# Shared expert of layer 0 moved from the expert stage into the routing stage, and a wide block table

## The diff under test

The shared expert leaves the expert stage, which runs 72 blocks instead of 104. It is computed in `route0` for blocks of 512 tokens in plain f32, with its weights as the standing operand of the first product (512 tokens as columns), and its second product is summed in PSUM on the first output projection. The routing stage gets a new order of work, constants loaded from ScalarE's queue, and one PSUM bank for the router's tiles. The table is computed with one wide comparison and two sums instead of a chain over seven experts, in both layers. Layer 1's biases are loaded in `project1`, which no longer loads and adds the shared rows.

```diff
-SORTED = TILES
-ROWS = (SORTED + SLOTS_MAX) * P
+ROWS = SLOTS_MAX * P
...
     def table(self, e, step, py):
...
-        for x in range(EXPERTS - 1):
-            e.tensor_scalar(self.part[:], self.blocks[:], self.cum[0:1, x:x + 1], self.shift[0:1, x:x + 1],
-                            ALU.is_ge, ALU.mult)
-            step(e.scalar_tensor_tensor(self.ids[:], self.blocks[:], self.cum[0:1, x:x + 1], self.ids[:], ALU.is_ge, ALU.add))
-            step(e.tensor_tensor(self.rows[:], self.rows[:], self.part[:], ALU.add))
+        step(e.tensor_tensor(self.past[:], self.blocks[:].unsqueeze(1).to_broadcast(t),
+                             self.cum[0:1, later].unsqueeze(2).to_broadcast(t), ALU.is_ge))
+        step(e.reduce_sum(self.ids[:], self.past[:].rearrange("p x n -> p n x"), AX_X))
+        step(e.tensor_tensor(self.past[:], self.past[:], self.skip[0:1, later].unsqueeze(2).to_broadcast(t), ALU.mult))
+        step(e.reduce_sum(self.jump[:], self.past[:].rearrange("p x n -> p n x"), AX_X))
+        step(e.tensor_tensor(self.rows[:], self.rows[:], self.jump[:], ALU.add))
...
 def route0(nc, I, scr, ident, G, w1, w2):
...
         @b.tensor
         def _(e):
-            e.wait_ge(loaded, 16 * len(consts))
...
+            def first(i, half):
+                e.wait_ge(evac, taken("o1", i))
+                if 2 * i + half:
+                    e.wait_ge(x2_ok, 2 * i + half)
+                for k in range(2):
+                    a = 2 * half + k
+                    for c in range(CH):
+                        r = e.matmul(pA[:, k, :], oT[1][:, c, a * P:(a + 1) * P], wo[1][:, c, :],
+                                     start=(c == 0), stop=(c == CH - 1))
+                r.then_inc(p1_ok, 1)
+
+            def hidden(i, f):
+                e.wait_ge(evac, taken("nx", i))
+                for k, free in enumerate((sg_ok, h_ok)):
+                    if 2 * i + f:
+                        e.wait_ge(free, 2 * i + f)
+                    for c in range(CH):
+                        r = e.matmul(pH[:, k, :], ws1[:, c, k * FF0 + f * P:k * FF0 + (f + 1) * P], nxT[:, i % 2, c, :],
+                                     start=(c == 0), stop=(c == CH - 1))
+                    r.then_inc(hid, 1)
+
+            def out(i):
+                e.wait_ge(evac, taken("o0", i))
                 if i:
+                    e.wait_ge(acc_ok, i)
+                e.wait_ge(h_ok, FC * (i + 1))
+                for a in range(BT):
+                    for c in range(CH):
+                        e.matmul(pB[:, a, :], oT[0][:, c, a * P:(a + 1) * P], wo[0][:, c, :], start=(c == 0), stop=False)
+                    for f in range(FC):
+                        r = e.matmul(pB[:, a, :], hT[:, f, a * P:(a + 1) * P], ws2[:, f, :], start=False,
+                                     stop=(f == FC - 1))
+                r.then_inc(y_ok, 1)
...
+            turn_o(1, 0)
+            e.wait_ge(wo_in[1], 16)
+            first(0, 0)
+            first(0, 1)
+            e.wait_ge(wo_in[0], 16)
+            e.wait_ge(loaded, 16 * len(consts))
             for i in range(BLOCKS):
+                e.wait_ge(nx_ok, i + 1)
+                turn("nx", i, nx[:, i % ND])
                 if i + 1 < BLOCKS:
+                    turn_o(1, i + 1)
+                e.wait_ge(evac, taken("nx", i))
+                slots.logits(e, i, nxT[:, i % 2], wr)
+                if i + 1 < BLOCKS:
+                    first(i + 1, 0)
                 if i:
+                    hidden(i - 1, 0)
                 if i + 1 < BLOCKS:
+                    first(i + 1, 1)
+                if i:
+                    turn_o(0, i - 1)
+                    hidden(i - 1, 1)
+                slots.rank(e, i)
+                if i:
+                    out(i - 1)
+            hidden(BLOCKS - 1, 0)
+            turn_o(0, BLOCKS - 1)
+            hidden(BLOCKS - 1, 1)
+            out(BLOCKS - 1)
...
         @b.scalar
         def _(e):
+            for j in (1, 0):
+                e.dma_start(wo[j][:], chunked(I[("wo", "wo2")[j]])).then_inc(wo_in[j], 16)
+            for dst, src in consts:
+                e.dma_start(dst, src).then_inc(loaded, 16)
...
             for i in range(BLOCKS):
+                take_nx(i)
                 if i + 1 < BLOCKS:
+                    take_o(1, i + 1)
+                slots.exp(e, i)
+                if i + 1 < BLOCKS:
+                    squares(i + 1, 0)
                 if i:
+                    silu(i - 1, 0)
+                if i + 1 < BLOCKS:
+                    squares(i + 1, 1)
                 if i:
+                    take_o(0, i - 1)
+                    silu(i - 1, 1)
+                if i + 1 < BLOCKS:
+                    root(i + 1)
...
         @b.vector
         def _(e):
...
+            for i in range(BLOCKS):
+                slots.shift(e, step, i)
+                if i + 1 < BLOCKS:
+                    add_first(i + 1, 0)
+                slots.choose(e, step, i)
+                if i:
+                    multiply(i - 1, 0)
+                if i + 1 < BLOCKS:
+                    add_first(i + 1, 1)
+                    variance(i + 1)
+                if i:
+                    multiply(i - 1, 1)
+                if i + 1 < BLOCKS:
+                    norm(i + 1)
+                slots.place(e, step, i)
+                if i + 1 < BLOCKS:
+                    sum_up(i + 1)
+                else:
+                    slots.table(e, step, G["py0"])
+                if i:
+                    add_out(i - 1)
+            multiply(BLOCKS - 1, 0)
+            multiply(BLOCKS - 1, 1)
+            add_out(BLOCKS - 1)
...
 def moe(nc, I, scr, ident, name, w1, w2, b1, b2, G, layer):
...
-        NB = SORTED + SLOTS_MAX - first
+        NB = SLOTS_MAX
...
-                e.dma_start(b1[:], I["b1"].rearrange("x f -> (x f)").partition_broadcast(P)).then_inc(bias_in, 16)
-                e.dma_start(b2[:], I["b2"].rearrange("x f -> (x f)").partition_broadcast(P)).then_inc(bias_in, 16)
...
-                e.wait_ge(bias_in, 32)
...
 def project1(nc, I, scr, ident, G, b1, b2):
...
             load(1)
+            for dst, name in ((b1, "b1"), (b2, "b2")):
+                e.dma_start(dst[:].rearrange("p x f -> p (x f)"), I[name].rearrange("x f -> (x f)").partition_broadcast(P)
+                            ).then_inc(bias_in, 16)
...
             def combine(i):
                 k, n = i % 2, i % ND
-                e.wait_ge(row_in[k], 32 * (i // 2 + 1))
-                step(e.tensor_tensor(acc[:, n], acc[:, n], own[:, k], ALU.add))
+                e.wait_ge(row_in[n], 16 * (i // ND + 1))
                 e.wait_ge(got_in[k], 32 * BT * (i // 2 + 1))
```

More of the change, by code:

```diff
@@ L822, in __init__ @@
         self.start = s.sb("g_start", [P, EXPERTS])
-        self.blocks = s.sb("g_blocks", [1, SORTED + SLOTS_MAX])
+        self.blocks = s.sb("g_blocks", [1, SLOTS_MAX])
         self.tri, self.ones = s.sb("g_tri", [P, P]), s.sb("g_ones", [P, P])
@@ L922, in place, with table @@
         e.tensor_copy(G["pos"][:, :, tiles], G["posf"][:, :, tiles]).then_inc(self.pos_ok, 1)
-    def table(self, e, step, py, shared):
+    def table(self, e, step, py):
         G = self.G
@@ L934, in table @@
         step(e.tensor_tensor(self.tot[:], self.cum[:], self.nb[:], ALU.subtract))
-        step(e.tensor_scalar(self.tot[:], self.tot[:], float(P), float(SORTED * P), ALU.mult, ALU.add))
+        step(e.tensor_scalar(self.tot[:], self.tot[:], float(P), None, ALU.mult))
         e.tensor_tensor(self.tot[:], self.tot[:], self.start[:], ALU.subtract)
-        e.tensor_scalar(self.shift[:], self.nb[:], -float(P), float(TOK), ALU.mult, ALU.add)
-        e.tensor_scalar(self.rows[:], self.blocks[:], float(P), float(SORTED * P), ALU.mult, ALU.add)
-        step(e.tensor_scalar(self.ids[:], self.blocks[:], 0.0, 1.0 if shared else 0.0, ALU.is_ge, ALU.mult))
+        e.tensor_scalar(self.skip[:], self.nb[:], -float(P), float(TOK), ALU.mult, ALU.add)
+        e.tensor_scalar(self.rows[:], self.blocks[:], float(P), None, ALU.mult)
+        later, t = slice(0, EXPERTS - 1), [1, EXPERTS - 1, SLOTS_MAX]
+        step(e.tensor_tensor(self.past[:], self.blocks[:].unsqueeze(1).to_broadcast(t),
+                             self.cum[0:1, later].unsqueeze(2).to_broadcast(t), ALU.is_ge))
         for j in range(2):
@@ L1011, in route0 @@
+        slots = Slots(s, G, ND, True)
         slots.prod2 = s.sb("g_prod2", [P, 2, TILES])
         pT = s.ps("pT", [P, CH, BLK])
[L1013 to L1016, removed]
+        pA = s.ps("pA", [P, 2, DIM])
+        pB = s.ps("pB", [P, BT, DIM])
+        pH = s.ps("pH", [P, 2, BLK])
+        loaded, wo_in = s.sem("loaded"), [s.sem(f"wo_in{j}") for j in range(2)]
@@ L1017, in route0 @@
+        o_in = [[s.sem(f"o{j}_in{k}") for k in range(2)] for j in range(2)]
+        xn_in = [s.sem(f"xn_in{k}") for k in range(2)]
+        x_in = [s.sem(f"x_in{k}") for k in range(ND)]
         turned, evac = s.sem("turned"), s.sem("evac")
[L1018 to L1021, removed]
```

(185 more changed lines are left out.)

174 lines of the change are left out of this document (79 added, 95 removed).

## The computation

```python
X = X + out                                   # out: latent attention @ Wo.T
nx = _rmsnorm(X, g2)
xf = nx.reshape(-1, d)
logits = xf @ Wr.T + expert_bias
rw = jax.nn.softmax(logits, axis=-1)
topw, topi = jax.lax.top_k(rw, TOP_K)         # 2 of 8 experts
topw = jax.nn.softmax(topw, axis=-1)
combine = jnp.sum(jax.nn.one_hot(topi, NUM_EXPERTS) * topw[..., None], axis=1)
shared = _swiglu(xf, sW1, sW2, sW3)           # (silu(x @ w1.T) * (x @ w3.T)) @ w2.T, for every token
h = jax.nn.silu(jnp.einsum('td,efd->etf', xf, eW1)) * jnp.einsum('td,efd->etf', xf, eW3)
eo = jnp.einsum('etf,edf->etd', h, eW2)
specialist = jnp.einsum('te,etd->td', combine, eo)
return X + (shared + specialist).reshape(B, S, d)
```

## Baseline

| | |
|---|---|
| time before, median of 3 executions | 3942.95 us (3940.7 to 3944.44) |
| the profiled execution's own time, and its span | 3942.99 us, 3941.2 us |
| mean granted TensorE clock | 0.866 |
| busy: TensorE, VectorE, ScalarE, GpSimd | 79%, 75%, 62%, 64% of the span |
| routing of layer 0, first DMA to the end of the table | 2618.6 to 2831.2 us |
| first transpose to last output of layer 0's experts | 2844.3 to 3175.6 us |

### Its profile

How to read it: one execution, slowest core, us unless ns; L and a number is a source line. 1 busy time by engine, 2 the same in 40 slices (tenths; PEclk the granted TensorE clock), 3 DMA queues, 4 the chain that set the end, 5 groups by cost and what they waited for, 6 DMA issues and landing times. The chain is left out here.

```text
span 3941.2 us, 81715 instructions
## 1 busy us (share of the span) xinstructions
PE 3124.8 (79%) x22944; PEld 2123.5 (54%) x22945; DVE 2963.3 (75%) x5345; ACT 2438.9 (62%) x4282; POOL 2523.9 (64%) x1424
## 2 busy tenths in 40 slices
PE   7838877777788787788888788866499966599899
PEld 4525544455455555455555555545477744488666
DVE  4449999999999999999999999945533346355444
ACT  2338888888888888887888888853244433122211
POOL 1249889889889888988988988856500046610131
PEclk9968888988878879887888888787699977799999
DMA  4561001141001231001231001026322256522342
GB/s 134 175 121 35 21 24 36 38 73 36 20 24 36 42 69 36 20 24 36 46 65 36 21 24 36 20 100 222 120 84 84 83 163 222 200 76 67 101 142 85
DMA packets 250779, 295.53 MB, mean 75 GB/s; under 512 B 30037, under 2 KB 216149, under 8 KB 250133
## 3 DMA queue, kind: packets, MB, share of 16 engines
q1 hardware_dynamic: 216116, 225.02, 20.1%
q0 software_dynamic: 16608, 49.04, 3.7%
q10 hardware_dynamic: 17664, 16.78, 1.3%
HBM read 144.49 MB, written 146.28 MB: 74 GB/s over the span
## 5 line engine op out<-in xcount | busy, mean ns | idle before, releaser
L804 POOL TENSOR_SCALAR at_w<-at_sb,at_m 128x784 f32<-128x784 f32 x512 | 1148.2, 2243 | 247.3 <-DVE at_m L764 218.7
L622 PE MATMUL at_pT<-ident,at_w 128*128 128x128 f32 x5120 | 844.5, 317 | 327.3 <-ACT at_wT L705 295.4
L622 PEld LDWEIGHTS at_pT<-ident,at_w 128*128 128x128 f32 x5120 | 671.0, 161 | 737.7 <-ACT at_wT L705 506.5
L807 POOL TENSOR_TENSOR at_w<-at_w,at_sb 128x784 f32<-128x784 f32 x512 | 949.6, 1855 | 42.7
L685 ACT ACTIVATE at_sb<-at_pS 128x1024 f32<-128x1024 f32 x640 | 670.4, 1048 | 346.4 <-PE at_pS L610 195.5
L705 ACT ACTIVATE at_wT<-at_pT 128x512 f32<-128x512 f32 x1280 | 707.4, 619 | 8.2 <-PE at_pT L622 7.1
L764 DVE MAX8 at_m<-at_cut 128x8 f32<-128x1024 f32 x512 | 628.8, 1228 | 46.5
L741 DVE MAX8 at_m<-at_sb 128x8 f32<-128x1024 f32 x512 | 620.2, 1211 | 49.4 <-ACT at_sb L685 29.9
L695 ACT ACTIVATE at_w<-at_w,at_negm 128x1024 f32<-128x1024 f32 x512 | 596.9, 1166 | 56.8 <-POOL at_w L807 52.2
L759 DVE MATCH_REPLACE8 at_cut<-at_m,at_sb 128x1024 f32<-128x1024 f32 x512 | 618.6, 1208 | 1.9 <-issue 1.8
L612 PE MATMUL at_pS<-at_k,at_q 96*128 96x512 bf16 x1024 | 348.1, 425 | 67.3 <-issue 37.5
(11 more groups left out here) (261 smaller groups left out, 3929.0 us busy)
## 6 DMA issues: line engine op xcount, KB each, us to landing
scr_xs<-at_zero SPq DMA_DIRECT2D x28, 1408.0 KB, 6.1
e_xb<-scr_xs SPq DMA_DIRECT2D x176, 128.0 KB, 2.1
scr_ys<-e_yb SPq DMA_DIRECT2D x176, 128.0 KB, 1.7
at_q<-scr_qP SPq DMA_DIRECT2D x96, 128.0 KB, 5.0
at_k<-scr_kP SPq DMA_DIRECT2D x96, 128.0 KB, 7.6
scr_o<-at_o ACTq DMA_DIRECT2D x64, 128.0 KB, 1.8
rt_o<-scr_o SPq DMA_DIRECT2D x16, 512.0 KB, 6.0
e_raw<-in_e_w POOLq DMA_DIRECT2D x16, 512.0 KB, 5.5
```

Source lines behind the costliest of these rows:

```text
L622: m = e.transpose(pT[:, j, (c % 4) * P:(c % 4 + 1) * P], w[:, u % R, c * P:(c + 1) * P], ident[:])
L804: e.tensor_scalar(w[:, z, CUT:], sb[:, z, CUT:], m8[:, z, TOPK - 1:TOPK], None, ALU.is_ge).then_inc(pmask, 1)
L807: e.tensor_tensor(w[:, z, CUT:], w[:, z, CUT:], sb[:, z, CUT:], ALU.mult).then_inc(pmask, 1)
```

## Forecast, written ahead of the run

TensorE was taken to pace layer 0's expert stage, while the routing stage had TensorE idle time. The terms -100 (blocks) + 20 (routing) - 8 (layer 1's biases) - 5 (table and add) gave -93 us, 3850 us, range 3822 to 3886.

## On the chip

Run time went down by 2.4%.

The kernel now takes 3847.85 us, median of 4 executions (3839.11 to 3851.86), against 3942.94 us before: a ratio of 0.9756, 95% interval 0.9738 to 0.9775, or 95 us less. The profiled execution is one of the longer ones, with a span of 3850.1 us against 3941.2.

What follows compares the result with a forecast made beforehand.

Steps and rivals of the forecast that it cites:

- the 32 blocks: Layer 0's expert stage: TensorE sets the pace, so 32 blocks at 3.11 us each remove 100 us, all on the path.
- the longer routing stage: Routing stage of layer 0: estimated 20 us longer once it takes over the shared expert's work.
- added matmuls: Routing stage: 64 matmuls of 512 columns (about 64 us) and 64 of 256 (35 us), about 99 us.
- Both reasons that the prediction named: Routing stage: TensorE's idle quarter takes some added work, and a denser TensorE gets a higher clock than 0.78.
- the earlier start: Routing stage: first block starts earlier, without both projections and the wait for all constants (24.7 us of idle).
- the size of a block: Routing stage's loop: a block takes 26 to 28 us instead of 21.
- layer 1's start: Layer 1's expert stage: first blocks no longer wait for the biases (12.6 us wait through VectorE); 8 us taken as gain.
- the limit named: Layer 1's expert stage: the expert weights may end the wait instead of the biases, so 8 us of 12.6.
- the shorter table and the dropped addition: The shorter table chain and the dropped add of shared rows together give about 5 us.
- The way to the other side: Routing clock stays near 0.75, handoffs serialize; all 99 us plus some 25 us, about 3955 us; slower by over 0.2%: 0.03.

## Review

### Why the prediction was right in its sum, and where its steps missed

The main cause of the outcome is the 32 blocks that layer 0's expert stage no longer runs. The prediction took 100 us for them, from a pace of 3.11 us a block; with these blocks alone left out of the old kernel that stage fell from 330.9 to 230.4 us, 100.5 us, and in the changed kernel by 101.9. TensorE set the pace there (in the changed kernel it is busy in 93% of the stage, at a clock of 0.98), so work taken out came out whole. Leaving them out made the old kernel 92.7 us faster, as much as the whole change (95.1 us): the shared expert's cost in its new place and the gain from the other parts of the change cancel.

The prediction put 20 us on the longer routing stage, for about 99 us of added matmuls. The matmuls were sized well: 94.3 us, at 0.96 us for 512 columns and 0.51 us for 256. The stage was 18.7 us longer in the profile after, and about 10.5 us longer in two more profiles with the same shared-expert code, one with layer 1's biases loaded late, one with the old chain of the table put back (236.1 and 236.5 us against 225.7). In the first of these two, TensorE's busy time in the stage was 9.5 + 153.0 + 34.1 = 196.6 us, where the old kernel had 19.7 + 98.4 + 6.6 = 124.7, and its idle time 39.5 us, where the old kernel had 101.0. So 61.5 of the 71.9 us went into time in which TensorE had stood still.

What the added work itself costs is shown by the changed kernel without its shared expert, whose routing stage takes 208.3 us, against 236.1 with it: 28 us. By their own lines the shared expert's matmuls take 60.6 + 32.8 = 93.4 us, but TensorE's busy time rises by 59.3 us only (9.4 + 111.2 + 16.7 = 137.3 without), and its idle time falls from 71.0 to 39.5, by 31.5 us. The 34 us between 93.4 and 59.3 are not all the clock's. The lines of the other matmuls, which are the same in both kernels, add up to 143.8 us without the shared expert and to 123.2 beside it: 20.6 us are given back, at a clock of the loop of 0.94 instead of 0.78. The other 13.5 us are overlap: the record of a matmul often starts before that of the last one ends, so that the lines add up to 216.6 us in 196.6 us of busy time with the shared expert, and to 143.8 in 137.3 without. Both reasons that the prediction named, the idle time and the clock, are there; the idle time gave more.

Against these 28 us stands the rest of what changed in the stage, above all its new order: without any shared expert it makes the stage 17.4 us shorter than before, 13.6 us of it before the first normed block, which the prediction expected from the earlier start but did not put a number on. The prediction did not see where most of the old idle time in the loop lay. In each of the eight blocks TensorE stood 3 to 6.5 us for VectorE's sum of the one-hot tiles, before the matmuls that rank the tokens, 38.9 us in all; the new order puts other matmuls in front of them. The line of these matmuls in the old kernel, then in the changed one without its shared expert (with it the wait is 0.0 us):

```profile
L872 PE MATMUL rt_g_pR<-rt_g_both,rt_g_tri 128*128 128x32 f32 x16 | 4.9, 397 | 38.9 <-DVE rt_g_both L904 38.9
```

```profile
L878 PE MATMUL rt_g_pLR<-rt_g_both,rt_g_tri 128*128 128x32 f32 x16 | 3.0, 274 | 4.6 <-DVE rt_g_both L914 4.6
```

The stage without the shared expert gained less than that wait, as other waits came in and the same output projections took 45.7 + 39.9 = 85.6 us there, where the old kernel had 70.9.

The step that missed is the size of a block. The prediction said 26 to 28 us instead of 21; from the third block's transposes to the seventh's (2698.9 to 2795.1 us) the changed kernel took 96.2 us for four blocks, 24.0 us each, where the old one took 21.4 (2705.4 to 2791.1). In four steady blocks the clock was 0.98 and TensorE was busy in 95%. Over eight blocks the prediction has 16 to 32 us too much. That the stage still came out near 20 us is luck: with such blocks the start and the end would have had to give 20 to 36 us back, and in the profile after they gave 5.3, a first part 12.3 us shorter and a drain 7.0 us longer. The first norm waited 8.8 us for the shared expert's weights, and the last block's shared expert drained behind the table (the drain 47.3 us, the old one 40.3). The two errors cancel.

For layer 1's start the prediction took 8 us, because the split of the expert weights would then end the wait. The stretch to the first output became 9.1 us shorter (38.6 to 29.5), and putting the biases back to their late load alone brought 38.3 us again. The wait of 6.1 us for the split of the weights is the limit named.

For the shorter table and the dropped addition it took 5 us, and this term missed too. Layer 1's projection and routing, which held the addition and one of the two tables, became 0.6 us shorter in the profile, and with the old chain of the table put back alone the whole took 3842.3 us against 3847.85, no loss at all. In layer 1 the table's chain takes 7.4 us from the last token positions to its end, against 9.5 us with the old chain put back, so it is only 2.1 us shorter, and it was not the last thing: in layer 0 it ends at 2843.8 us, while TensorE's drain goes on to 2857.8; in layer 1 it ends at 3301.1 us, while the last scatter is issued at 3303.6. The addition was not put back by itself.

So the terms as the profiles show them are -102 + 19 - 9 - 1, with another -2 in layer 1's experts and +3 in the attention ahead, against -100 + 20 - 8 - 5. The way to the other side did not come: a loop that stays at a clock near 0.75 with all the work and some 25 us of new waits on top, 3955 us. The clock rose, and TensorE waited 6.2 us in all for the gated products and 3.1 us for the norm's sums and the transposed rows; its longest wait for another engine, 17.5 us for the normed rows, came before the first two blocks and not in the steady loop.

The times of the whole kernel say the same. The old kernel without the 32 blocks takes 3847.89 us and the changed one without the shared expert 3817.02, so order, biases and the rest give 30.9 us. The changed kernel is 95.1 us faster than its own runs of before, and without the shared expert 123.5 us, so the shared expert costs 28.4 us in its new place.

What stays open: single executions of one kernel differ by 10 us and more, so terms of 1 to 3 us are read from single profiles only. It was not tried to let the first norm go without the shared expert's weights, which would test whether its 8.8 us are on the path. And the move also changed the shared expert's arithmetic, from three reduced-precision products to plain f32; what each of the two, the new place and the new form, is worth by itself was not tried.

### What to carry to other kernels

Work in a stage where one engine is full is worth its whole duration; the same work in a stage where that engine has gaps costs a part of it, here 28 of 93 us, so look for a stage with idle TensorE before making a full one faster. Count also what the work already there gains from a higher clock, here 20.6 us by its own lines. Look for the wait that can be filled: here 38.9 us of TensorE's idle time stood before a few small matmuls, and with the new order of work nearly all of it was gone. And before shortening a chain, find what ends last beside it: the table became shorter in both layers and the kernel did not, because a drain and a scatter ended later.

### What the runs showed of the hardware

The granted clock of TensorE changed within one stage with how full its work was. In the windows below, of the kernel after, the engine comes from 13.6 us in which it was busy for 0.9. It then runs at the lower of the two levels, a granted clock of 0.50, although its matmuls follow each other closely up to 2660 us. Between 2660 and 2670 us VectorE's sums, a table load and the norm hold it back, 4.5 us busy in 10. The shared expert's matmuls fill the gaps from 2680 us on, and the clock is 0.90 and then 1.00.

```profile
core 0: us, PE busy (x) PEld busy (x) DVE busy (x) ACT busy (x) POOL busy (x), PEclk, DMA share, GB/s
2636.00:2649.60 13.60, 0.87 (x5) 0.41 (x4) 2.93 (x8) 2.40 (x6) 2.37 (x3) 0.69 0.92 319
2649.60:2660.00 10.40, 10.37 (x40) 9.03 (x40) 2.79 (x6) 3.90 (x6) 0.00 (x0) 0.50 0.36 114
2660.00:2670.00 10.00, 4.47 (x13) 3.41 (x12) 5.02 (x26) 3.30 (x10) 0.00 (x0) 0.67 0.00 1
2670.00:2680.00 10.00, 9.88 (x39) 8.97 (x40) 4.48 (x16) 3.90 (x6) 5.76 (x6) 0.50 0.18 66
2680.00:2690.00 10.00, 10.00 (x33) 5.76 (x33) 7.25 (x21) 4.65 (x13) 8.93 (x9) 0.90 0.23 69
2690.00:2700.00 10.00, 9.34 (x47) 7.67 (x45) 7.31 (x19) 2.41 (x5) 2.91 (x3) 1.00 0.67 234
2700.00:2720.00 20.00, 19.11 (x90) 14.23 (x91) 12.36 (x42) 9.90 (x21) 11.82 (x12) 1.00 0.62 211
```

The Trainium skill's page "TensorE: Matmul & The Clock Gate" (Part 1, "What's actually happening") describes the reduced clock as the default, which activity releases; the trace agrees, 0.50 behind the nearly idle stretch and 0.98 in the steady loop. When the clock rises differs from one execution to the next: with the same routing code another profile had 0.80 in its first 10 us of the loop, and its stage was 8 us shorter.

A small operation of VectorE was stretched twelvefold beside GpSimd. The sum of the two one-hot tiles, 128x32, took 0.19 us at its shortest and 2.29 us as the median of eight. The timeline shows it starting just behind GpSimd's 2.35 us subtraction and ending with it (VectorE, then GpSimd, kernel after):

```profile
2805.13 2.29 DVE L914 TENSOR_TENSOR rt_g_both<-oh 128x32 f32<-128x32 f32 x1
```

```profile
2805.02 2.35 POOL L1335 TENSOR_TENSOR w<-rt_raw,w 128x1024 fp32r<-128x1024 f32 x1
```

The Trainium skill's page "SBUF — State Buffer" ("Who interferes with whom") says that a VectorE instruction with two SBUF inputs contends with a GpSimd instruction that reads SBUF, and that issue order decides which of two blocks; this pair agrees, 2.29 us beside 2.35, the subtraction having started 0.1 us earlier. It happened less often before: one of the eight sums took 2.28 us there and the others 0.19, three of eight took about 2.3 us in the changed kernel without its shared expert, and five of eight in the changed kernel. So how often the two meet changes with the order and with the amount of work.
